# Reading the upper halves of fp32 words as bf16 parts, with larger h groups and a shorter ring of weights

### What is the reference?

```python
# B = 8, S = 512, D_IN = D_OUT = 2048, RANK = 16, 32 adapters, all float32
result = jnp.einsum('bsd,od->bso', x, base_weight) + base_bias
A = lora_A_w[adapter_ids]
Bw = lora_B_w[adapter_ids]
h = jnp.einsum('bsd,brd->bsr', x, A)
result = result + jnp.einsum('bsr,bor->bso', h, Bw)
return x + result
```

### Which lines change?

Before, ScalarE cast x to the first bf16 part (16 casts), VectorE subtracted it from x, ScalarE cast the rest to the second part (16 casts), and VectorE subtracted again for the third. After, the first part is the upper half of each fp32 word of x, read in place with a stride of two bf16 elements, and the second is the upper half of each word of the rest; the two subtractions on VectorE stay. The parts have eight slots instead of four, and h is taken in two groups of eight chunks, after chunks 9 and 14, instead of four groups of four, after chunks 5, 8, 11 and 14. The rest and the third part have buffers of their own and no longer use the output stage. The rings of rounded high and low weight pieces have four slots instead of six, by which `G_BEFORE` goes from 20 to 18 and `TAKE_BEFORE` from 21 to 19.

```diff
-RING = 6
+RING = 4
-GROUP = 4
-PARTS_AT = {4: (0,), 5: (1,), 6: (2,), 7: (3,), 11: (4, 5), 12: (6, 7), 14: (8, 9), 15: (10, 11), 17: (12, 13), 18: (14, 15)}
-GROUP_AFTER = {5: 0, 8: 1, 11: 2, 14: 3}
+GROUP = 8
+PARTS_AT = {4: (0,), 5: (1,), 6: (2,), 7: (3,), 8: (4,), 9: (5,), 10: (6,), 11: (7,),
+            14: (8, 9), 15: (10, 11), 16: (12, 13), 17: (14, 15)}
+GROUP_AFTER = {9: 0, 14: 1}
...
-        x_parts = sb("x_parts", [P, GROUP, 2, S], BF16)
+        x_rest = sb("x_rest", [P, GROUP, S])
+        x_third = sb("x_third", [P, GROUP, S], BF16)
...
-        third = stage[:, 2:STAGE, :].bitcast(BF16)
-        def rest_of(j):
-            return stage[:, j % 2, :]
+        def upper(words):
+            return words.bitcast(BF16)[:, 1:2 * S:2]
         def x_part(j, part):
-            slot = j % GROUP
-            return third[:, slot // 2, slot % 2 * S:(slot % 2 + 1) * S] if part == 2 else x_parts[:, slot, part, :]
+            if part == 2:
+                return x_third[:, j % GROUP, :]
+            return upper(x_raw[:, j, :] if part == 0 else x_rest[:, j % GROUP, :])
...
# ScalarE
-                for j in PARTS_AT.get(i, ()):
-                    if j >= GROUP:
-                        act.wait_ge(h_used, j // GROUP)
-                    nc.scalar.copy(x_part(j, 0), x_raw[:, j, :]).then_inc(x1_done, 1)
-                for j in PARTS_AT.get(i, ()):
-                    act.wait_ge(rest_done, j + 1)
-                    nc.scalar.copy(x_part(j, 1), rest_of(j)).then_inc(x2_done, 1)
...
# VectorE
-                    dve.wait_ge(x3_done, CHUNKS)
...
                 for j in PARTS_AT.get(i, ()):
-                    dve.wait_ge(x1_done, j + 1)
-                    if j >= 2:
-                        dve.wait_ge(x3_done, j - 1)
-                    nc.vector.tensor_tensor(rest_of(j), x_raw[:, j, :], x_part(j, 0), ALU.subtract).then_inc(rest_done, 1)
+                    if j >= GROUP:
+                        dve.wait_ge(h_used, j // GROUP)
+                    nc.vector.tensor_tensor(x_rest[:, j % GROUP, :], x_raw[:, j, :], x_part(j, 0), ALU.subtract).then_inc(
+                        rest_done, 1)
                 for j in PARTS_AT.get(i, ()):
-                    dve.wait_ge(x2_done, j + 1)
-                    nc.vector.tensor_tensor(x_part(j, 2), rest_of(j), x_part(j, 1), ALU.subtract).then_inc(x3_done, 1)
+                    dve.wait_ge(rest_done, j + 1)
+                    nc.vector.tensor_tensor(x_third[:, j % GROUP, :], x_rest[:, j % GROUP, :], x_part(j, 1),
+                                            ALU.subtract).then_inc(x3_done, 1)
```

More of the change, by code:

```diff
@@ L150, in build_program @@
         w_used = sem("w_used")
-        x1_done = sem("x1_done")
         rest_done = sem("rest_done")
-        x2_done = sem("x2_done")
         x3_done = sem("x3_done")
```

### What did one profiled run look like?

One profiled execution on the slowest core, in us unless ns is written; L12 is line 12 of the kernel. 1 busy time (PEld: TensorE's weight loads), 2 busy tenths in 40 slices (PEclk: granted clock), 3 DMA queues, 4 the chain that ended last, 5 costly groups with the idle time before them and its releaser, 6 DMA issues.

```text
span 213.1 us, 2506 instructions; the slowest of 8 cores (191.8 to 213.1 us)
## 1 busy us (share of the span) xinstructions
PE 208.6 (98%) x883; PEld 168.1 (79%) x883; DVE 88.1 (41%) x116; ACT 64.9 (30%) x88; POOL 13.5 (6%) x28
## 2 busy tenths in 40 slices
PE   7899999999999999999999999999999999999994
PEld 5688888688688778867888788888888888888884
DVE  0576876967966264415545005050140505010102
ACT  2466647768345164314011101111101111000000
POOL 1001400200000000000431001010010101010100
PEclk9988888888888888888888888888888899999999
DMA  5998999796062220230843703507010101000001
GB/s 134 266 310 282 324 310 339 188 298 243 0 197 97 88 78 35 98 98 5 285 156 122 224 2 83 168 21 216 9 49 3 49 0 49 0 21 33 31 18 49
DMA packets 9213, 26.52 MB, mean 124 GB/s; under 512 B 1280, under 2 KB 1680, under 8 KB 9072
## 3 DMA queue, kind: packets, MB, share of 16 engines
q1 hardware_dynamic: 7344, 20.91, 31.9%
q0 software_dynamic: 1424, 5.12, 6.8%
q10 hardware_dynamic: 432, 0.33, 0.5%
HBM read 22.16 MB, written 4.19 MB: 124 GB/s over the span
## 4 chain that ended last, share of the span: by engine, by line
PE 95%; DMA 2%; DVE 1%; ACT 0%; issue 0%; DVEq 0%; ACTq 0%
PE bank L385 91%; PE bank L395 2%; DMA w_raw<-w_early 2%; PE bank L400 1%; PE bank L500 1%; ACT w_hi L243 0%; DVE stage L284 0%; DVE stage L376 0%; DVE stage L372 0%; PE bank L453 0%; PE bank L454 0%; DVEq L375 0%; DVEq L374 0%; DVEq L370 0%; DVEq L369 0%
## 5 line engine op out<-in xcount | busy, mean ns | idle before, releaser
L385 PE MATMUL bank<-x_hi,w_hi 128*128 128x512 f32 x253 | 92.5, 425 | 0.7 <-ACT w_hi L243 0.7
L385 PE MATMUL bank<-x_hi,w_lo 128*128 128x512 f32 x253 | 91.7, 422 | 0.0
L385 PE MATMUL bank<-x_lo,w_hi 128*128 128x512 f32 x253 | 91.7, 422 | 0.0
L385 PEld LDWEIGHTS bank<-x_hi,w_hi 128*128 128x128 f32 x253 | 52.9, 211 | 14.3 <-issue 3.9
L385 PEld LDWEIGHTS bank<-x_hi,w_lo 128*128 128x128 f32 x253 | 53.3, 211 | 11.0
L385 PEld LDWEIGHTS bank<-x_lo,w_hi 128*128 128x128 f32 x253 | 53.3, 211 | 10.8
L259 ACT CAST w_hi<-w_raw 128x1024 fp32r<-128x1024 f32 (+1 forms) x33 | 33.1, 1002 | 85.7 <-PE bank L385 83.2
L284 DVE SCALAR_TENSOR_TENSOR stage<-bank,bias_sb,x_raw 128x512 f32<-128x512 f32 (+1 forms) x16 | 11.3, 731 | 83.5 <-PE bank L385 71.7
L329 DVE TENSOR_TENSOR w_lo<-w_raw,w_hi 128x1024 fp32r<-128x1024 f32 (+1 forms) x33 | 37.8, 1161 | 18.1 <-ACT w_hi L259 17.8
L233 POOL DMA_DIRECT2D out_t<-stage x15 | 8.1, 542 | 153.5 <-DVE stage L284 153.0
L268 ACT CAST x_parts<-stage 128x512 bf16<-128x512 f32 x16 | 9.8, 621 | 11.7 <-DVE stage L345 11.7
(11 more groups left out here) (52 smaller groups left out, 37.8 us busy)
## 6 DMA issues: line engine op xcount, KB each, us to landing
w_raw<-w_late SPq DMA_DIRECT2D x18, 512.0 KB, 4.7
w_raw<-w_early SPq DMA_DIRECT2D x15, 448.0 KB, 10.6
x_raw<-x_t SPq DMA_DIRECT2D x16, 256.0 KB, 10.9
out_t<-stage POOLq DMA_DIRECT2D x15, 256.0 KB, 2.9
w_raw<-w_early SPq DMA_DIRECT2D x1, 256.0 KB, 5.7
w_raw<-w_early ACTq DMA_DIRECT2D x1, 192.0 KB, 4.5
out_t<-stage SPq DMA_DIRECT2D x1, 128.0 KB, 1.7
out_t<-stage ACTq DMA_DIRECT2D x1, 128.0 KB, 1.7
```

What stands on the lines that cost most here:

```text
L385: return pe.matmul(banks[n % BANKS][:], ws[:, i % RING, col * P:(col + 1) * P], xs[:, c, :], start=start, stop=stop)
```

### What were the times without the change?

| | before |
|---|---|
| time, median of 3 (lowest to highest) | 215.53 us (215.32 to 215.58) |
| the profiled execution's own time | 214.65 us |
| its span (slowest core, core 5) | 213.1 us |
| spans of cores 0 to 5 / 6 and 7 | 212.6 to 213.1 / 191.8 and 192.4 us |
| granted TensorE clock of cores 0 to 5 / 6 and 7 | 0.858 to 0.860 / 1.000 |
| TensorE, VectorE, ScalarE busy | 208.6, 88.1, 64.9 us |

### What did the forecast say?

The prediction took TensorE to bound the kernel, busy 208.6 of 213.1 us. From 215.53 us it subtracted 0.65 us for two h groups fewer, giving 214.9 us, range 213.7 to 216.3 us.

### What happened to the run time?

The changed kernel takes 214.9 us (median of 15 runs) where the kernel before takes 215.4 us (median of 15 in the same measurement). The ratio compares fast executions only, and the changed kernel's two at 220.9 and 220.45 us, in which a die stood at a lower clock than in the others, are not among them.

What follows compares the result with a forecast made beforehand.

Steps and rivals of the forecast that it cites:

- The size of an edge: TensorE entering and leaving an h group: 0.10 + 0.12 + 0.12 = 0.34 us a group, about 0.65 us back for two fewer.
- The sum 215.53 - 0.65 = 214.9 us: Whole kernel: the 215.53 us taken for the kernel before, less about 0.65 us for two h groups fewer.
- The casts that left ScalarE: ScalarE's 32 casts of x, 9.3 and 9.8 us busy: removing them shortens no wait on the path.
- The ring of four: Rounded weight pieces: four slots instead of six, made at most three pieces ahead; said to fit.
- the parts behind piece 17: Tightest case: cast 1.0, subtraction 1.16, four x subtractions 2.8, together 5.0 us against a 5.5 us chunk; late costs under 1 us.
- The strided reads: Inside an h group, four overlapping matmuls reading every second bf16 element: expected to stay at one chunk per 0.26 us.
- the way to 219 us: Strongest way to a slower end: strided streams no longer side by side, twice the time per chunk, 16 steps adding 4.2 us.
- The clock: Granted clock, 0.81 from 15 to 150 us: less ScalarE work might raise it sooner, but nothing in the rows bears that out.

### Why was the prediction right?

The prediction was 214.9 us, faster by the edges of two h groups, and the measured time was 214.9 us. The main cause of the measured gain is that TensorE changes from the main products to the 32-column h products and back twice instead of four times. Each such visit costs 0.30 to 0.34 us beside its work, on TensorE, which has no slack. At the clock of 0.81, at which the slowest cores ran in the timed runs, the stretch from the first h group to the product with the mask shrank from 57.42 to 34.70 us, of which 22.06 us are main products that now come before it: 0.66 us are the two visits. The mechanism and its size were right; that the total agrees to 0.1 us is partly luck, as told below.

- The size of an edge. From three late steps in the timeline, 0.10 + 0.12 + 0.12 us, the prediction took 0.34 us a group and 0.65 us for two. The trace of the changed kernel shows the same 0.34 us with groups twice as long, and the longer stretch 0.66 us for two. At full clock, where the cores of the tests mostly ran, the kernel before with its casts and contiguous parts kept but with two groups spent 0.60 us less in that stretch. With the changed kernel's h taken in four groups instead of two it is 0.65 us more, and seven groups cost 1.29 us more in all; in both of these a wait of 0.27 us for the last parts, which the changed kernel has at full clock, is gone. In one execution the changed kernel with four groups had two cores at 0.81, which took 213.3 and 213.1 us, against 213.17 us for such cores of the kernel before. The Trainium skill, in TensorEngine Tiling (Array Packing), Key Properties, says that changing the tiling mode drains TensorE. These traces fit that: late steps stand at each change, with no semaphore wait, their cost does not grow with the number of chunks, and the first weight load behind a change starts only together with its product, where elsewhere it starts a step of 0.26 us ahead. What TensorE does inside the 0.34 us was not tested.
- The sum 215.53 - 0.65 = 214.9 us. Both terms came out smaller: the kernel before took 215.40 us in the 15 runs, and the gain was 0.5 us by the medians and 0.6 us (0.4 to 0.8) by the ratio; on lowered cores of another chip it was 213.10 - 212.60 = 0.50 us. The two differences cancel, and this is the luck in the exact figure. A step that the prediction left out explains part of the smaller gain. Where the clock fell, it rose again at 169.4 to 171.1 us in all traces of either kernel but one, whatever work was left. So 0.66 us saved before that only lets 0.66 us more of work be done at 0.81, work which at full clock takes 0.66 x 4.76 / 5.52 = 0.57 us. This is an estimate from these rows; the last 0.1 us is within the scatter of the cores.
- The casts that left ScalarE were said to bring nothing on the path, and at 0.81 they bring nothing. ScalarE's busy time fell by 17.6 us, and the kernel that kept all the casts, with two groups, was as fast: its lowered cores took 212.75 us, against 213.17 us for the kernel before beside it, and with its last parts made one step earlier 212.75 against 213.26 us. Its cores at full clock took 191.08 us, and those of the changed kernel 191.57 us on another chip. Only at full clock, and with the parts made where the changed kernel makes them, did the casts cost something: the last parts came 0.6 us late instead of 0.3.
- The ring of four was said to fit, with the parts behind piece 17 as the tightest case, 5.0 us of work in a chunk of 5.5 us. The changed kernel's trace has the last parts ready 0.57 us before TensorE asks. At full clock the chunk is 4.76 us, by the same sum 0.24 us too short, and there they are 0.3 us late on all 16 profiled cores at full clock. The margin was real and small, and it was the lower clock that kept it. A ring of four is not too short as such: with the casts kept and the parts made one step earlier, the ring of four gave no such wait at either clock.
- The strided reads were expected to keep the pace of 0.26 us a chunk. They do at the clock of 0.81 (0.263 us), so the way to 219 us did not come about. At full clock they take 0.231 us instead of 0.219 us, 0.2 us in all.
- The clock was said not to rise sooner by the change. In the two profiled executions it rose at 170.5 us before and at 175 us after, which hid the gain in the spans (213.1 and 213.3 us): 4.5 us at 0.81 cost about 0.6 us. On another chip both kernels had mean clocks of 0.858 to 0.861 and the clock rose at 170 us with the change, so the longer stretch is not the change's. All clocks recorded with the 15 timed runs of the changed kernel, apart from the two runs above 220 us and from cores at full clock, are 0.854 to 0.857. Those of the 15 runs of the kernel before are not recorded. Their time, 215.4 us, is 0.5 us above the 214.88 us that the same kernel takes at a mean clock of 0.86, and its profiled execution, at 0.86, took 214.65 us, less than any of the 15. Both would fit the longer stretch in the 15 runs; this is argued, not shown.
- Not foreseen: where no core was lowered, the gain was larger, 194.49 to 193.67 us, ratio 0.9965. In the traces, the time from the first product to the first h group is 0.67 us shorter, less the chunks between. This is a mean over cores that scatter by 1.3 us and more, so it is rough; of it 0.5 us was a wait for the parts of A that the kernel before has at its early first group. That something is gained there is also shown by the changed kernel with four groups, the first of them one chunk later and without that wait: its cores at full clock took 192.03 us against 192.44 us. The rest, from the first h group to the mask, gains only 0.16 us, because the 0.60 us from the edges pays 0.3 us for late parts and 0.2 us for strided reads.

### What carries over to other kernels?

On an engine that never waits, look for late steps where the shape of its work changes: three steps of 0.36 to 0.38 us among steps of 0.26 us, at each visit, made the gain, and collecting side products in fewer, longer visits removes them. Taking 17.6 us off an engine beside the path gave nothing at the clock that set the time. A margin of 0.5 us in a chunk of 5.5 us holds only as long as TensorE is that slow; check such margins at both clocks that the cores show. Compare the granted clock, stretch by stretch, before reading two spans as a difference: 4.5 us more at 0.81 hid the effect here, and a stretch between two marks in the program, at one clock, showed it within 0.01 us on every core.

### What did the runs show of the hardware?

- Four bf16 matmuls side by side on 32 columns each take 0.217 to 0.219 us a chunk with contiguous moving operands at full clock, and 0.231 us where they read every second element. Within one group the contiguous stream ran ahead of the strided ones. At the clock of 0.81 both take 0.263 us.
- The lowered clock does not always take a whole die. Of the changed kernel's cores, 0 and 1 were at 0.81 until 170 us while 2 and 3 ran at full clock with the same work. The Trainium skill, in TensorE: Matmul & The Clock Gate, Seeing it yourself, gives a limiter that takes the whole die to 13/16 of the clock and holds it while the load lasts. The level agrees (0.81 in the rows). The extent and, in most executions, the end do not: here cores fell in pairs (in all but one of 132 recorded executions), on one chip all eight cores stayed at 1.00 in 26 of 29 executions of the kernel before, and in the traces the clock came back at 170 or 175 us with TensorE busy for all of each 5 us stretch. Only in the two runs above 220 us did cores of a die keep a mean of 0.816 to 0.822. Here the rows decide.
- VectorE's subtraction with a bf16 operand at a stride of two elements takes 684 ns, against 685 ns contiguous.
